# Loading order and first normalisation in three parts, and a reordered last turn, in a four-layer graph network kernel

### What does this kernel compute?

```python
h = maximum(layernorm(x), 0); x = x + L0(h)   # agg[dst] += (h @ W[edge_type])[src]; plus bias and h @ loop_weight
h = maximum(layernorm(x), 0); x = x + L1(h)   # four SAGE layers: mean, max over neighbours, sum, mean
h = maximum(layernorm(x), 0); x = x + L2(h)   # relu(sum over edges of edge_weight * (h @ W)[src])
h = maximum(layernorm(x), 0); x = x + L3(h)   # relu((concat of summed h and summed edge features) @ W, scaled by degrees)
```

### Which lines change?

SyncE loads dst first, then the first five tiles of x, then the weights, and only then the other edge data and the rest of x. The first normalisation is done in three parts (tiles 0 to 4, 5 to 9, 10 to 24), with three square roots on ACT: the first ahead of tile 0, the second in the fifth tile, the third in the ninth, right before tile 10 goes in. DVE makes the packed edge records after the one-hot matrices instead of before; the memory fills at DVE's start move behind the ranking. In flatten the five offsets of a group are loaded into registers together, where each tile loaded its own. At the end, the sums of the group of tiles 20 to 22 come right after the product of tile 22, and the second product of tile 23 comes behind them; DVE's steps for tile 23 move accordingly. Semaphore counts are renumbered (not shown).

```diff
@@ -391,7 +391,9 @@
         mark = sb("mark", [1, MARKS])
-        HOT0 = 3
+        HOT0 = 0
+        FIRST_LN = ((0, UN), (UN, 2 * UN), (2 * UN, T))
+        LN = len(FIRST_LN) + 1
...
@@ -531,21 +533,23 @@
         def _(sp):
-            for a, v in enumerate((dst_in, src_in, type_in)):
-                sp.dma_start(edge_i[:, a, :], v.rearrange("(p c) -> p c", p=EP)).then_inc(ld["edges"], 16)
-            sp.dma_start(edge_i[:, 3, :].bitcast(F32), weight_in.rearrange("(p c) -> p c", p=EP))\
-                .then_inc(ld["edges"], 16)
-            FT = N // P
-            sp.dma_start(x[:, 0:FT, :], x_in[0:FT * P, :].rearrange("(t p) f -> p t f", p=P)).then_inc(ld["x"], 16)
-            sp.wait_ge(ld["zero_x"], 1)
-            sp.dma_start(x[0:N - FT * P, FT, :], x_in[FT * P:N, :]).then_inc(ld["x"], 16)
+            sp.dma_start(edge_i[:, 0, :], dst_in.rearrange("(p c) -> p c", p=EP)).then_inc(ld["edges"], 16)
+            sp.dma_start(x[:, 0:UN, :], x_in[0:UN * P, :].rearrange("(t p) f -> p t f", p=P)).then_inc(ld["x"], 16)
...
                 .then_inc(ld["w0"], 16)
+            for a, v in ((1, src_in), (2, type_in)):
+                sp.dma_start(edge_i[:, a, :], v.rearrange("(p c) -> p c", p=EP)).then_inc(ld["order"], 16)
+            sp.dma_start(edge_i[:, 3, :].bitcast(F32), weight_in.rearrange("(p c) -> p c", p=EP))\
+                .then_inc(ld["order"], 16)
+            FT = N // P
+            sp.dma_start(x[:, UN:FT, :], x_in[UN * P:FT * P, :].rearrange("(t p) f -> p t f", p=P)).then_inc(ld["x2"], 16)
+            sp.wait_ge(ld["zero_x"], 1)
+            sp.dma_start(x[0:N - FT * P, FT, :], x_in[FT * P:N, :]).then_inc(ld["x2"], 16)
...
@@ -554,12 +558,12 @@
-            sp.wait_ge(pr["hot"], 3)
+            sp.wait_ge(pr["hot"], 2 * HS + 3)
...
             sp.dma_start(key_dram[:].rearrange("(h l) -> h l", l=P), hist[:, 4, :]).then_inc(ld["order"], 16)
-            sp.wait_ge(ld["order"], 16)
+            sp.wait_ge(ld["order"], 64)
...
@@ -896,10 +900,12 @@
         def _(act):
-            def roots(n):
-                act.wait_ge(ln_var, n + 1)
-                act.activation(std[:, :], std[:, :], ACT.Sqrt).then_inc(ln_std, 1)
+            def first_roots(c):
+                a, z = FIRST_LN[c]
+                act.wait_ge(ln_var, c + 1)
+                act.activation(std[:, a:z], std[:, a:z], ACT.Sqrt).then_inc(ln_std, 1)
+                act.wait_ge(ln_ready, c + 1)
...
@@ -917,10 +923,8 @@
-            roots(0)
+            first_roots(0)
             S = L["t0"]
-            act.wait_ge(ln_ready, 1)
...
@@ -949,6 +953,7 @@
                 if isinstance(t, int) and t == UN - 1:
+                    first_roots(1)
...
@@ -962,15 +967,17 @@
                         turned0(t + 1, u)
+                    if isinstance(t, int) and t + 2 == 2 * UN:
+                        first_roots(2)
...
             go_in(UN + 1, 0)
-            loop(act, (T - UN) // 2, pair_out, tail=1)
-            act.wait_ge(ld["order"], 96)
+            loop(act, (T - UN) // 2, pair_out, head=2, tail=1)
+            act.wait_ge(ld["order"], 144)
...
@@ -1200,10 +1207,10 @@
                 t = tile_at(q)
-                act.wait_ge(ln_ready, 2 + TI + T + q)
+                act.wait_ge(ln_ready, LN + TI + T + q)
...
                     .then_inc(S["rows"], 1)
-                if 0 < q < T - 1:
+                if 0 < q < T - 2:
...
@@ -1216,8 +1223,9 @@
                 if q == T - 1:
+                    summed_turned(q)
+                if q >= T - 2:
                     second6(q - 1)
-                    summed_turned(q)
...
@@ -1538,6 +1546,8 @@
                 w(pe, S["part1"], q)
+                if q >= T - 2:
+                    pe.wait_ge(S["rest"], q)
...
@@ -1566,7 +1576,7 @@
                 for j, g in enumerate(GROUPS[:-1]):
-                    if q == g[-1] + 1:
+                    if q == g[-1] + (1 if j < len(GROUPS) - 2 else 0):
...
@@ -1604,51 +1614,27 @@
             ve.wait_ge(pr["const"], 8)
-            ch(ve.tensor_copy(iota_f[:, :], iota_i[:, :]))
-            ch(ve.tensor_copy(part_f[:, :], part_i[:, :]))
             ch(ve.tensor_copy(iota_b, iota_i[:, :]))
-            ch(ve.memset(idx[:, 0, :], ZROW))
-            ch(ve.memset(idx[:, 1, :], ZROW * R))
-            ch(ve.memset(wt[:, :], 0.0))
-            ch(ve.memset(bias_parts[:, :, :], 0.0))
-            ch(ve.memset(ones_b[:, :], 1.0))
-            ch(ve.memset(round_tile[:, :], 0))
-            ch(ve.memset(attr_sum[:, :, :], 0.0))
-            ch.link(ve.memset(cap_of[:, :], float(SLOTS)))
-            ch.link(ve.memset(cap_of[:, 0:1], float(CAP)))
-            ch(ve.tensor_scalar(attr_last[:, :], cap_of[:, :], -1.0, float(E), ALU.mult, ALU.add))
-            ch.link(ve.tensor_scalar(part_q[:, 0:1], part_i[:, :], 5, None, ALU.logical_shift_right))
-            ch(ve.tensor_copy(part_qf[:, :], part_q[:, 0:1]))
-            ve.wait_ge(ld["edges"], 64)
+            ve.wait_ge(ld["edges"], 16)
...
-            e3 = edge3.rearrange("p (c r) -> p c r", r=3)
-            e3i = edge3.bitcast(I32).rearrange("p (c r) -> p c r", r=3)
-            ve.tensor_copy(e3i[:, :, 0], edge_i[:, 1, :]).then_inc(pr["hot"], 1)
-            ve.scalar_tensor_tensor(out=e3i[:, :, 1], in0=edge_i[:, 1, :], scalar=float(R), in1=edge_i[:, 2, :],
-                                    op0=ALU.mult, op1=ALU.add).then_inc(pr["hot"], 1)
-            ve.tensor_copy(e3[:, :, 2], edge_i[:, 3, :].bitcast(F32)).then_inc(pr["hot"], 1)
-            def layer_norm():
-                def sums(i):
-                    for u in range(UN):
-                        ch(ve.bn_stats(stats[:, i * UN + u, :], x[:, i * UN + u, :]))
-                loop(ve, TI, sums, ch)
+            def layer_norm(c):
+                a, z = FIRST_LN[c]
+                for t in range(a, z):
+                    ch(ve.bn_stats(stats[:, t, :], x[:, t, :]))
...
-                for t in range(T):
+                for t in range(a, z):
...
                 ch.sync()
-                ve.tensor_scalar(std[:, :], mv[:, :, 1], EPS, None, ALU.add).then_inc(ln_var, 1)
-                ve.wait_ge(ln_std, 1)
-                ch.link(ve.reciprocal(rstd[:, :], std[:, :]))
-                ve.scalar_tensor_tensor(out=nmr[:, :], in0=mv[:, :, 0], scalar=-1.0, in1=rstd[:, :],
+                ve.tensor_scalar(std[:, a:z], mv[:, a:z, 1], EPS, None, ALU.add).then_inc(ln_var, 1)
+                ve.wait_ge(ln_std, c + 1)
+                ch.link(ve.reciprocal(rstd[:, a:z], std[:, a:z]))
+                ve.scalar_tensor_tensor(out=nmr[:, a:z], in0=mv[:, a:z, 0], scalar=-1.0, in1=rstd[:, a:z],
...
@@ -1664,12 +1650,24 @@
             hot(0, 0)
-            ve.wait_ge(ld["x"], 32)
-            layer_norm()
+            ve.wait_ge(ld["x"], 16)
+            layer_norm(0)
+            hot(1, 1)
...
             ve.tensor_scalar(loopw, loopw, HALF, None, ALU.mult).then_inc(ld["loopw"], 1)
-            hot(1, 1)
             loop(ve, HS // 2, hot_dst, first=1)
+            ve.wait_ge(ld["x2"], 32)
+            layer_norm(1)
+            ve.wait_ge(ld["order"], 48)
+            e3 = edge3.rearrange("p (c r) -> p c r", r=3)
+            e3i = edge3.bitcast(I32).rearrange("p (c r) -> p c r", r=3)
+            ve.tensor_copy(e3i[:, :, 0], edge_i[:, 1, :]).then_inc(pr["hot"], 1)
+            ve.scalar_tensor_tensor(out=e3i[:, :, 1], in0=edge_i[:, 1, :], scalar=float(R), in1=edge_i[:, 2, :],
+                                    op0=ALU.mult, op1=ALU.add).then_inc(pr["hot"], 1)
+            ve.tensor_copy(e3[:, :, 2], edge_i[:, 3, :].bitcast(F32)).then_inc(pr["hot"], 1)
+            ch(ve.tensor_copy(iota_f[:, :], iota_i[:, :]))
+            ch(ve.tensor_copy(part_f[:, :], part_i[:, :]))
+            ch.sync()
...
@@ -1694,14 +1692,27 @@
             ch.sync()
-            ve.wait_ge(ld["order"], 32)
+            layer_norm(2)
+            ve.wait_ge(ld["order"], 80)
...
-            ve.wait_ge(ld["order"], 80)
+            ch(ve.memset(idx[:, 0, :], ZROW))
+            ch(ve.memset(idx[:, 1, :], ZROW * R))
+            ch(ve.memset(wt[:, :], 0.0))
+            ch(ve.memset(bias_parts[:, :, :], 0.0))
+            ch(ve.memset(ones_b[:, :], 1.0))
+            ch(ve.memset(round_tile[:, :], 0))
+            ch(ve.memset(attr_sum[:, :, :], 0.0))
+            ch.link(ve.memset(cap_of[:, :], float(SLOTS)))
+            ch.link(ve.memset(cap_of[:, 0:1], float(CAP)))
+            ch(ve.tensor_scalar(attr_last[:, :], cap_of[:, :], -1.0, float(E), ALU.mult, ALU.add))
+            ch.link(ve.tensor_scalar(part_q[:, 0:1], part_i[:, :], 5, None, ALU.logical_shift_right))
+            ch(ve.tensor_copy(part_qf[:, :], part_q[:, 0:1]))
+            ve.wait_ge(ld["order"], 128)
...
@@ -1750,10 +1761,12 @@
                 apart(ve)
+                _, offs = nc.values_load_multi_w_load_instructions(
+                    small_i[0:1, 0, i * UN:(i + 1) * UN], engines=[ve.engine], min_val=0, max_val=ROUNDS,
```

(38 more changed lines are left out.)

### What did one profiled run look like?

One profiled execution on the slowest core, in us unless ns is written; L12 is line 12 of the kernel. 1 busy time (PEld: TensorE's weight loads), 2 busy tenths in 40 slices (PEclk: granted clock), 3 DMA queues, 4 the chain that ended last, 5 costly groups with the idle time before them and its releaser, 6 DMA issues.

```text
span 2695.0 us, 32362 instructions
## 1 busy us (share of the span) xinstructions
PE 2037.0 (76%) x10968; PEld 1301.5 (48%) x10968; DVE 1600.0 (59%) x2941; ACT 556.0 (21%) x1121; POOL 1503.7 (56%) x1487
## 2 busy tenths in 40 slices
PE   4999355557752999897999999978998526576577
PEld 3555243434322888443444444434887315455455
DVE  8793666663355778115588888757022655656654
ACT  1344133332113433221111111111011111111110
POOL 0145677777775433127677777720011777777773
PEclk9999555558876999898999999989999557787788
DMA  4335566674535989127787888833343334444462
GB/s 131 118 144 177 176 164 165 165 178 150 157 111 156 330 292 332 47 85 220 230 252 244 247 254 246 253 90 123 100 127 111 97 104 127 153 153 129 152 148 83
DMA packets 244435, 452.89 MB, mean 168 GB/s; under 512 B 117900, under 2 KB 148116, under 8 KB 237489
## 3 DMA queue, kind: packets, MB, share of 16 engines
q0 software_dynamic: 88016, 283.11, 35.7%
q1 hardware_dynamic: 62494, 109.50, 12.0%
q10 hardware_dynamic: 93764, 58.28, 7.2%
HBM read 357.41 MB, written 93.43 MB: 167 GB/s over the span
## 4 chain that ended last, share of the span: by engine, by line
PE 26%; POOL 10%; DMA 7%; DVE 6%; issue 5%; DVEq 1%; ACT 0%; SPq 0%; POOLq 0%; ACTq 0%
PE ps_o L1452 11%; POOL G L826 10%; PE ps_o L1471 5%; DMA G<-table_hp,idx 3%; DMA G<-table,idx 3%; PE ps_T L1471 2%; PE ps_T L1435 2%; DVE acc L1831 2%; DVE acc L1837 1%; PE ps_o L1530 1%; PE ps_o L1408 1%; DVE H L2255 1%; PE ps_T L1530 1%; DVE acc L1872 1%; DMA wreg<-adj_ranked 1%
## 5 line engine op out<-in xcount | busy, mean ns | idle before, releaser
L826 POOL DMA_INDIRECT G<-table,idx x832 | 840.5, 1010 | 258.9 <-issue 211.1
L1837 DVE TENSOR_TENSOR acc<-acc,G 128x256 f32 (+1 forms) x832 | 465.8, 560 | 335.7 <-DMA G<-table,idx 175.1
L826 POOL DMA_INDIRECT G<-table_hp,idx x416 | 432.8, 1040 | 142.1 <-issue 86.5
L1452 PE MATMUL ps_o<-x,wreg 128*128 128x512 bf16 x1875 | 412.2, 381 | 8.4 <-DMA wreg<-adj_ranked 4.4
L1831 DVE SCALAR_TENSOR_TENSOR acc<-G,wt,acc 128x256 f32 x416 | 201.7, 485 | 196.5 <-DMA G<-table,idx 143.4
L1452 PEld LDWEIGHTS ps_o<-x,wreg 128*128 128x128 bf16 x1875 | 184.3, 98 | 240.4 <-issue 21.8
L1471 PE MATMUL ps_o<-acc,G 128*128 128x256 bf16 x1700 | 264.1, 273 | 0.0
L758 POOL DMA_INDIRECT table<-H,node_of x25 | 24.0, 961 | 298.8 <-ACT H L1164 296.0
L1315 PE MATMUL ps_o<-wreg 128*128 128x100 bf16 x588 | 117.8, 370 | 82.5 <-DVE wreg L1948 82.5
L1262 PE MATMUL ps_o<-wreg,tile_T 128*128 128x512 f32 x400 | 178.2, 596 | 0.0
L1471 PEld LDWEIGHTS ps_o<-acc,G 128*128 128x128 bf16 x1700 | 166.8, 98 | 19.8
(11 more groups left out here) (305 smaller groups left out, 3032.6 us busy)
## 6 DMA issues: line engine op xcount, KB each, us to landing
table<-G ACTq DMA_DIRECT2D x25, 1024.0 KB, 4.0
wreg<-adj_ranked SPq DMA_DIRECT2D x60, 384.0 KB, 4.7
G<-table,idx POOLq DMA_INDIRECT x832, 2.8
G<-adj_ranked SPq DMA_DIRECT2D x28, 384.0 KB, 3.1
adj<-wreg ACTq DMA_DIRECT2D x13, 800.0 KB, 5.5
adj_ranked<-G SPq DMA_DIRECT2D x25, 416.0 KB, 7.3
G<-adj_ranked SPq DMA_DIRECT2D x25, 416.0 KB, 3.2
wreg<-adj_ranked SPq DMA_DIRECT2D x25, 416.0 KB, 5.4
```

The costliest lines, as they stand in the source:

```text
L826: po.indirect_dma_start(out=gathered(width, h, u), out_offset=None, in_=table, in_offset=bass.IndirectOffsetOnAxis(ap=idx[:, kind, r:r + 1 ...
L1452: mm = pe.matmul(sum_bank(j, t)[:, :], piece_of(m, n, z - a)[:, b, (t - a) * P:(t - a + 1) * P], set_part(SETS[j][n - 1 - b], k), start=b ...
L1837: return ve.tensor_tensor(view[:, t, :], view[:, t, :], row, ALU.max if kind == "max" else ALU.add)
```

### How fast was the old version?

| | us |
|---|---|
| median of three runs | 2689.53 |
| lowest and highest | 2688.23, 2692.68 |
| time of the profiled execution | 2696.95 |
| its span in the profile | 2695.0 |

### What happened to the run time?

The edit hardly moved the run time (-0.44%).

The changed kernel took 2679.99 us in the median of six runs (2673.75 to 2683.69), the kernel before, run beside it, 2692.22 us. The ratio is 0.9956, with a 95% interval of 0.9945 to 0.9966: 11.8 us faster, between 9.2 and 14.8 us. The prediction had said 2674.5 us, 15 us less than the 2689.5 us from which it started.

A forecast was written before the change was run, and what follows sets the result against it. The prediction had PE busy from its first products to the table's end, with DVE's late ranking regained in flatten. It summed 2689.5 - 12.5 (first gather) - 3 (last turn) = 2674 us and predicted 2674.5 us, between 2667 and 2684.

The forecast's parts named there:

- PE's products start about 16.4 us earlier: First stage: with dst, five tiles of x and the weights first, PE's first products move from 39.94 to about 23.5 us.
- The ranking starts near 118 us, 6 us late: First stage, DVE: comparisons move from 112.06 to near 118 us, behind ACT's square root in the ninth tile.
- Loading five offsets at a time takes 14 us out of flatten: Flatten: about 20 of 25 register-load idles of 0.83 us go, 16.6 us, of which some 14 get through.
- POOL's fetches of the windows: Flatten: 25 window fetches at 1.25 us each let only some 14 of the 16.6 us saving through.
- the forecast 266.5 us: End of the first stage: the accumulator's fill moves from 274.70 to about 266.5 us, the first gather to about 268 us.
- The last turn gains 3 us: Last turn: group about 6.7 us earlier, tile 23's second product of about 3.5 us behind it; end's sums gain 3 us.
- 6.7 had been said: Last turn: the group that began at 2625.51 us begins about 6.7 us earlier, as DVE no longer stalls for tile 23.
- tile 23's second product at 3.5 us: Last turn: this product, about 3.5 us, now stands behind the group and ahead of the end's sums.
- What lies between only moves with the first gather: From the first gather to the last turn: no change of its own, only the first gather's shift, 12.5 us earlier.
- 12.5 and 3 us had been forecast: The two summed gains: first gather 12.5 us earlier, from 280.38 to about 268 us, and 3 us at the end's sums.

### Why was the prediction right in its way and too large in its size?

The main cause of the measured gain is the first gather, which starts 10.1 us earlier (280.38 to 270.26 us), and as the change is built this takes two parts of it together. Two chains end there: the products and stores of the table, and the lists of indices with the fill of the accumulator. The early inputs make the first chain 17 us shorter and the second one 5 us longer; the loading of registers for five tiles together takes that back from the second chain, and more. With the register loads put back alone, the changed kernel took 2694.59 us beside 2694.3 us before, ratio 1.000 (0.9991 to 1.001), and its first gather stood at 280.95 us. With the loads together alone in the kernel before, the ratio was 1.0002 (0.9989 to 1.0015), and the first gather stood at 279.91 us. Two things stay open: which of the early inputs moves PE's products, and whether the loads together would still be needed with the late square root moved two tiles earlier (the estimate without them is a gather near 264.3 us).

In the stretch from start to first gather PE was the busiest engine, with 238.65 us of 280 before. The Trainium skill, page "Perfetto Trace Analysis", section "Identifying the Most-Contended Engine", says to optimise the engine with the highest occupancy first. In this trace that was only half of the matter: PE's chain moved forward by 17 us, and with the loads apart none of it was gained, since DVE's lists then ended 5 us later than before, at the place where the stores had ended.

Point by point:

- **PE's products start about 16.4 us earlier: right.** They started at 22.81 instead of 39.94 us (17.1 us), and the last store was issued at 257.98 instead of 275.20 us.
- **The ranking starts near 118 us, 6 us late, because its normalisation waits for a square root in the ninth tile: right.** It started at 117.04 us behind a wait of 22.54 us. With that root two tiles earlier it started at 100.40 us, and the first gather came at 263.52 us, where the landing of the table's last store was what POOL waited for.
- **Loading five offsets at a time takes 14 us out of flatten: this term was mis-sized.** From the first window's arrival to the fill it was 48.3 us before (226.37 to 274.70) and 36.4 us after (232.60 to 269.03), 11.9 us less. Beside the changed kernel with the loads apart it is 10.4 us (46.8 to 36.4 us), and in the kernel before, with the loads together alone, 8.9 us (48.3 to 39.5 us). The prediction took the whole gap of 0.83 us away for four tiles in five and kept it for the fifth. The waits of DVE in the first 300 us tell where the rest stayed (us in total, times, longest); the kernel before:

```profile
DVE wt L1758 <- DVE round_tile L1761: 11.4, 14, 0.8
DVE wt L1758 <- issue: 10.9, 11, 1.4
```

and the changed kernel:

```profile
DVE rstd L1635 <- ACT std L907: 23.1, 3, 22.5
...
DVE wt L1771 <- issue: 6.1, 5, 1.8
DVE wt L1771 <- DVE round_tile L1774: 4.6, 20, 0.6
```

  Twenty gaps of about 0.2 us remain (4.6 us), and the load for a group of five costs 1.2 us (6.1 us over five groups), not 0.83 us: 22.3 us of waits became 10.7 us. POOL's fetches of the windows, which the prediction had take some 2.6 us of the saving, took none that shows: no group of tiles but the first waited for its window. With this the fill started at 269.03 us instead of the forecast 266.5 us, and the gather at 270.26 instead of 268 us. The Trainium skill, page "DMA: Bandwidth & Descriptors", section "Latency and other measured facts", gives a floor of about 600 ns for a tensor_load. The trace agrees, if these gaps are that load: 0.83 against 0.19 us is 0.64 us for one.
- **The last turn gains 3 us, because DVE no longer stalls for tile 23: too much.** DVE's wait of 9.55 us for that tile is gone, and the group of tiles 20 to 22 did start earlier, by 5.9 us against the start of the last gather (6.7 had been said), but the stretch behind it grew by 5.0 us instead of 3.5 us. Over four profiles with the new order and two with the old the gain is 1.0 us, within their scatter, and alone it measured a ratio of 0.9992 (0.9982 to 1.0002). The step priced tile 23's second product at 3.5 us and left the rest as it was. That product with the wait behind it, for DVE's subtraction (1.4 to 2.6 us), took 3.3 us with the new order alone and 4.6 us in the changed kernel. What the step left out is tile 24: its first four matmuls take 2.0 to 2.1 us where they took 1.13 us right behind the group, and its first product 5.7 to 6.0 us to the start of the second instead of 4.8 us.
- **What lies between only moves with the first gather: right, but one pair of profiles did not show it.** Between the starts of the second and the last gather the two profiles differ by 4.65 us. In six profiles this stretch, where their code does not differ, took 895.48, 890.83, 894.06, 888.74, 892.28 and 891.12 us, in no order that follows the edits; so the 4.65 us are not told from the scatter between single executions.

So 10.1 us at the first gather and about 1 us at the end (itself not told from none) stand where 12.5 and 3 us had been forecast, and their sum lies inside the measured 9.2 to 14.8 us. Of the 5.5 us between the measured 2679.99 and the forecast 2674.5 us, about half is the gain that was put too high. The other 2.7 us are the kernel before, which took 2692.22 us in six runs and not the 2689.53 us of the three from which the forecast started.

### What carries over to other kernels?

Where a stage ends in a join, list every chain that must end there with its time in the trace before pricing a change. The gain is the later end before less the later end after, and not the shift of either chain. Here the lists would have let the gather start near 275.9 us before (an estimate: the fill at 274.70 us and the 1.2 us from fill to gather in the changed kernel), 4.5 us ahead of the stores. So shortening the lists alone was worth nothing, shortening the stores alone could not be worth more than 4.5 us, and those were lost when the same edit made the lists 5 us later. A part of a change that pushes work behind a slower engine's step, like the square root in the ninth tile, is found by asking which instruction now waits for it. Gains of a few us are read between anchors inside a profile, such as the start of a gather, in several profiles, and not from two spans.

### What did the runs show of the hardware?

A register load on DVE grew little with the number of values loaded. Ahead of a group of tiles, in the changed kernel, the load of five values left DVE idle for 1.2 us in the mean (1.0 to 1.8 us), and with the loads apart the load of one value at the same place for 0.9 us (0.3 to 1.3 us). It is not the same in every kernel: in the kernel before with the loads together it was 1.9 us (0.4 to 2.9 us).

At the end TensorE was granted a different clock for the same work. Tile 24's first product in the kernel before, right behind the group's sums, and in the kernel before with the new last turn alone, behind tile 23's product and a wait of 1.36 us (columns: stretch, us, PE busy with its count, granted clock as a share of full speed, DMA share, GB/s):

```profile
2641.07:2643.10 2.03, 1.51 (x8) 1.00 0.38 103
...
2632.46:2635.70 3.24, 2.66 (x6) 0.52 0.91 324
```

The first is the full level of 2.4 GHz, the second nearly all at the lower level of 1.2 GHz, and the four matmuls took 1.13 and 2.07 us. Over the whole stretch behind the group's sums and over the end's sums, the kernel before had

```profile
2641.20:2651.30 10.10, 4.14 (x13) 0.68 0.23 79
2651.30:2683.00 31.70, 30.18 (x258) 0.94 0.23 80
```

and the kernel before with the new last turn alone

```profile
2629.20:2643.80 14.60, 6.85 (x19) 0.62 0.41 136
2643.80:2675.00 31.20, 31.14 (x258) 0.91 0.22 78
```

There the end's first 24 matmuls took 5.30 us (4.64 us before). In the changed kernel's own profile the clock behind the group was 0.68 and these matmuls took 4.54 us, though PE's wait was longer; so the new order does not by itself set the clock at the end's sums.
